# Products of constants on TensorE in about forty waits of an eight-block network, in place of two behind fetches and one behind a scatter

## The chip, the cores and the metric

The kernel runs on one core of a Trainium2 chip. TensorE (PE) multiplies matrices, VectorE (DVE), ScalarE (ACT) and GpSimd (POOL) work on elements, and SyncE (SP) issues most of the transfers. The metric is the time of one execution in microseconds (us); the median of three runs before the change is 659.25 us. TensorE's clock is granted at one of two levels, 1.2 and 2.4 GHz, which the profile writes as 0.5 and 1.0.

## What is computed

The input is x of 4 x 512 tokens with 128 features, and a context of 4 x 32 rows. Eight blocks are each added to x, each after a layer norm of its own without weights:

```python
x = x + L0_xattn(ln(x), ctx)     # decoder layer, 8 heads of 16, feed-forward of 512, three norms
x = x + L0_ffn(ln(x))            # top-1 experts, 8 of them, capacity 128, ReLU
x = x + L1_xattn(ln(x), ctx)     # 2 heads of 64
x = x + L1_ffn(ln(x))            # 16 slots attend to the tokens, 16 gated experts, tokens attend to the slots
x = x + L2_xattn(ln(x), ctx)     # one projection of 64
x = x + L2_ffn(ln(x))            # top-2 experts, 8 of them, capacity 640, exact GELU
x = x + L3_xattn(ln(x), ctx)     # 16 heads of 8
x = x + L3_ffn(ln(x))            # top-2 of 8 experts, all computed for every token, hidden size 256
```

A router is a product with a 128 x 8 matrix. For the experts with a capacity a running count over the tokens gives each token its place, and it is zero (or the token itself) beyond the capacity.

## The kernel before

The tokens stand in four quarters t = 0 to 3 of 512 tokens, each of C = 4 chunks of 128 tokens (B = 4 quarters). Lists SEQ0 to SEQ3 name the stages in order: statistics, normalization (`scale`), transposition (`turn`), projections, attention, the router and so on. `wavefront` runs such a list on every engine in the same order: in step s the quarter t does its stage s - t, quarter 3 first. So each engine's program is a fixed list, and semaphores hold an engine at a product until its operand is there. A wait holds up everything behind it on the same engine.

On PE, `turn` (L632) transposes the four chunks of a quarter with four products into one bank of PSUM once VectorE or ScalarE has written the normalized tokens; 12 such stages have the numbers k = 0 to 11, counted by `n["turn"]`. Further names of the steps below: `project` (L644), `up` and `down` of the first layer's feed-forward (L676, L686), `out_tokens` (L662) after an attention, `fscore` and `fout` of the attentions with folded weights (L781, L798), `router` (L809), `count` (L864 to L869) for the running count, `invert` (L880) for the list of tokens by place, `placed` for the experts with a capacity (turns L1030, hidden layer L1052 or L963 to L965 in three products of high and low parts, second layer L1069), `whole_expert` (one expert of the second such layer computed for all tokens), `slot_experts` (L1135 to L1169) and `mixture` for the last experts (hidden layer L963 to L965, gate's bias L1126, second layer L1112).

`keep_busy(bank, times)` (L956 to L959) is a helper that runs products of two constants, a bf16 128 x 128 matrix of ones and a triangle that is repeated four times, 512 columns wide, into a bank whose content is not needed. It ran in three places: 14 times after PE had waited for the first quarter of the rows that come back from memory, behind each of the two expert layers with a capacity, and 9 times (`BUSY // 2 + 2`) after the wait for the scattered tokens of the second one (`sent`). The two constants are cast to bf16 by VectorE in its `heads` stage.

Of the kernel before, what the change touches and what calls it, by code (L numbers as in the profile page):

```python
# [31 lines left out]
P = 128  # L32
B = 4
# [71 lines left out]
BUSY = 14  # L105
# [113 lines left out]
def build(nc, ins, out):  # L219
    ctx = ExitStack()  # L220
    with ctx:
# [383 lines left out]
        def _(pe):  # L605
            mm = nc.tensor.matmul
            n = dict(turn=0, proj=0, smax=0, att=0, blk=0, g=0, h=0, normed=0, after_average=0, mix=0)
            source = {"xn": xn, "xs": xs}
            wq = {"L0q": W("L0q"), "Dk": W("Dk"), "CBq": W("CBq"), "L3q": W("L3q")}
# [3 lines left out]
            def turn(src, width, affine, fold):  # L613
                k = n["turn"]
                n["turn"] += 1
                normed = None if n["after_average"] else n["normed"] - 1
                n["after_average"] = 0

                def stage(t):

                    pe.wait_ge(tok_ready, 4 * k + t + 1)
                    if normed is not None:
                        pe.wait_ge(tok_act, 4 * normed + t + 1)
                    if k == 0 and t == 0:
                        pe.wait_ge(ld_c, 16)
                    if k == 0 and t == B - 1:

                        pe.wait_ge(k_sb, 1)
                        pe.wait_ge(v_sb, 1)
                    for c in range(width if src == "soft" else C):  # L630
                        from_ = big[:, 0, t, cols(c)] if src == "soft" else source[src][:, C * t + c, 0:width]
                        last = nc.tensor.transpose(ps[2 * t][:, cols(c)], from_, ident)  # L632
                    last.then_inc(turned, 1)
                return stage
# [12 lines left out]
            def out_tokens(name):  # L647
                w = wout[name]
                width = w.shape[0]
                k = n["turn"] - 1  # L650

                mixed_k = n["mix"] - 1

                def stage(t):
                    if name in ("L0o", "CBo", "L3o"):
                        pe.wait_ge(mixed, 4 * mixed_k + t + 1)
                    else:
                        pe.wait_ge(xT_ready, 4 * k + t + 1)
                    if name == "L0so":
                        pe.wait_ge(fused, 1)  # L660
                    for c in range(C):
                        last = mm(ps[2 * t + 1][:, cols(c)], xT[0:width, t, cols(c)], w, start=True, stop=True)  # L662
                    last.then_inc(out_mm, 1)
                return stage
# [191 lines left out]
            def count(name):  # L856
# [3 lines left out]
                def stage(t):  # L860
                    pe.wait_ge(oh_ready, 4 * k + t + 1)
# [12 lines left out]
            def invert():  # L874

                def stage(t):
                    pe.wait_ge(idx_ready, t + 1)
                    pe.wait_ge(named_ready, t + 1)
                    for c in range(C * t, C * t + C):
                        last = mm(ps[1][:, 0:2 * E], rank_hot[:, c, :], named[:, c, :, :].rearrange("p a b -> p (a b)"),  # L880
                                  start=c == 0, stop=c == B * C - 1)
                    if t == B - 1:
                        last.then_inc(inv_mm, 1)
                return stage
# [11 lines left out]
            def keys():  # L896
                def stage(t):
                    if t == 0:
# [7 lines left out]
                        daverage=daverage, count=count, invert=invert, scale=scale)  # L906
# [49 lines left out]
            def keep_busy(bank, times):  # L956

                for _ in range(times):
                    mm(bank[:, :], ones[:, :], bc(tri[:, :], [P, C, P], [1]), start=True, stop=True)  # L959

# [6 lines left out]
            def whole_expert(loaded):  # L967

                pe.wait_ge(loaded, 32 * E)
                pe.wait_ge(split, 8)  # L970

# [26 lines left out]
            def placed(name, k, loaded, bias, prepares):  # L998
# [3 lines left out]
                if name == "m2":  # L1002
                    pe.wait_ge(idx_ready, 2 * B)
                    count_second()
                    pe.wait_ge(idx_ready, 2 * B + 1)
# [8 lines left out]
                if name == "m2":  # L1014
                    pe.wait_ge(sent, SENT)
                    keep_busy(ps[7], BUSY // 2 + 2)
# [68 lines left out]
                if name == "m0":  # L1085
                    fold_values()

            def mixture(w, F, loaded, bias):

                FC = F // P  # L1090
                pe.wait_ge(oh_ready, 2 * B + 2)
# [28 lines left out]
                pe.wait_ge(loaded, 32 * E)  # L1120
                pe.wait_ge(gT_sb, 1)
# [11 lines left out]
            def slot_experts():  # L1133
                pe.wait_ge(att_ready, B)
                mm(ps[0][:, 0:D], attT[:, :], W("Do"), start=True, stop=True).then_inc(slot_mm, 1)  # L1135
                pe.wait_ge(slot_rows, 1)
# [11 lines left out]
                for i in range(2 * SE):  # L1148
# [5 lines left out]
                    elif i % 3 == 2:  # L1154
                        last.then_inc(ey_use, 1)
                pe.wait_ge(slot_rows, 3)
# [18 lines left out]
            pe.wait_ge(back[0], 16)  # L1175
            keep_busy(ps[2], BUSY)
# [4 lines left out]
            pe.wait_ge(back[0], 16 * 3)  # L1181
            keep_busy(ps[2], BUSY)
# [197 lines left out]
        def _(dve):  # L1380
# [275 lines left out]
            def keys():  # L1656
                def stage(t):
                    if t == 0:
                        dve.wait_ge(ld_r, 32)
                        prepared("L0")  # L1660
                return stage

            def heads():
                def stage(t):
                    if t == B - 1:
# [3 lines left out]
                        v.tensor_copy(tri[:, :], K("tri"))  # L1669
                        v.tensor_copy(ones[:, :], K("ones"))  # L1670
# [554 lines left out]
```

## Time and profile before

| What | Value |
|---|---|
| median of three runs | 659.25 us (657.8 to 661.18) |
| profiled execution | 659.0 us, its span 657.2 us |
| mean granted clock of TensorE | 0.823 |
| PE busy | 521.1 us (79%) |
| DVE, ACT, POOL busy | 354.1, 228.1 and 247.2 us |
| chain that ended last, by engine | PE 58%, DVE 21%, POOL 8%, issue 6%, DMA 4%, ACT 3% |

The busy time of PE includes what it takes at the low clock. The chain that ended last is followed back from the last instruction, at each step to what released it. A stretch is read with its granted clock beside the busy time of the engines.

### The profile page before, as it was taken

Reading aid. Unit: us, or ns where it says so; the run is one execution under the profiler, and the core shown is the slowest. Engines: PE = TensorE matmul, PEld = TensorE weight load, DVE = VectorE, ACT = ScalarE, POOL = GpSimd, SP = SyncE. Lnnn points to the kernel's source line nnn. Section 1 sums busy time; section 2 is a strip of 40 time slices with the busy share of each in tenths; the row PEclk is TensorE's granted clock in tenths of the full one; section 3 lists DMA queues with packets and bytes.
Section 4 is the critical chain, followed back from the end, with each engine's and each line's share of the span. In section 5 each row is a group of like instructions: output and inputs, shape, how many; then the busy total and the mean of one; then the engine's idle time right before and its main releaser. Section 6 shows DMA issues by size and latency. Waiting matters only on the chain.

```text
span 657.2 us, 8941 instructions
## 1 busy us (share of the span) xinstructions
PE 521.1 (79%) x3168; PEld 397.7 (61%) x3168; DVE 354.1 (54%) x1142; ACT 228.1 (35%) x435; POOL 247.2 (38%) x363
## 2 busy tenths in 40 slices
PE   3696992688589566895878959995499678999997
PEld 3443482677365333444667939995253366999997
DVE  4679339643896521289874134532775963333334
ACT  3631732223336310432343206330155144444441
POOL 4841868254434010284337742556380160000000
PEclk9789796569758967697557969998679867999999
DMA  8997600110800019800001122210900000000002
GB/s 290 330 140 172 234 1 16 49 36 29 305 0 1 0 59 263 247 9 0 1 13 53 48 73 59 75 39 22 256 1 1 0 1 0 1 1 1 1 1 64
DMA packets 63052, 47.57 MB, mean 72 GB/s; under 512 B 6150, under 2 KB 54869, under 8 KB 62880
## 3 DMA queue, kind: packets, MB, share of 16 engines
q1 hardware_dynamic: 59920, 41.54, 23.6%
q0 software_dynamic: 2656, 4.88, 2.4%
q10 hardware_dynamic: 432, 0.59, 0.3%
q8 instruction: 25, 0.41, 0.3%
q14 instruction: 19, 0.16, 0.1%
HBM read 34.75 MB, written 12.82 MB: 72 GB/s over the span
## 4 chain that ended last, share of the span: by engine, by line
PE 58%; DVE 21%; POOL 8%; issue 6%; DMA 4%; ACT 3%; SPq 0%; POOLq 0%; ACTq 0%; DVEq 0%
PE ps L1112 9%; PE ps L1069 6%; DVE st L1428 4%; POOL tok L2048 4%; PE ps L963 4%; PE ps L964 3%; PE ps L965 3%; PE ps L632 3%; DVE rz L1515 3%; PE ps L644 3%; PE ps L743 3%; PE ps L676 2%; PE ps L686 2%; PE ps L809 2%; DVE x L1795 2%
## 5 line engine op out<-in xcount | busy, mean ns | idle before, releaser
L1812 DVE SCALAR_TENSOR_TENSOR x<-ps,gate,x 128x128 f32<-128x128 f32 x128 | 36.0, 344 | 63.1 <-PE ps L1112 63.1
L632 PE MATMUL ps<-con,xn 128*128 128x128 f32 x144 | 35.7, 397 | 39.7 <-DVE xn L1444 32.4
L1112 PEld LDWEIGHTS ps<-moe_w,big 128*128 128x128 f32 x512 | 63.2, 196 | 4.1 <-issue 1.5
L1351 ACT ACTIVATE big<-ps,col 128x512 f32<-128x512 f32 x64 | 44.0, 688 | 59.5 <-PE ps L965 58.8
L1112 PE MATMUL ps<-moe_w,big 128*128 128x128 f32 x512 | 63.6, 280 | 0.0
L2124 POOL DMA_INDIRECT res<-qT,dest x43 | 42.1, 979 | 47.8 <-DVE qT L1787 40.5
L1286 ACT ACTIVATE xn<-x,negmean,rstd 128x128 f32<-128x128 f32 x56 | 24.6, 485 | 99.6 <-POOL negmean L1944 99.6
L1939 POOL TENSOR_SCALAR rstd<-mv 128x4 f32<-128x4 f32 x44 | 10.6, 242 | 123.4 <-DVE mv L1431 122.3
L632 PEld LDWEIGHTS ps<-con,xn 128*128 128x128 f32 x144 | 24.9, 205 | 52.3 <-DVE xn L1444 51.4
L1942 POOL TENSOR_TENSOR rstd<-rstd,half 128x4 f32<-128x4 f32 x44 | 46.0, 1046 | 0.0
L1515 DVE RECIPROCAL rz<-ps 128x512 f32<-128x512 f32 x12 | 40.1, 3345 | 9.6 <-PE ps L762 9.4
L1069 PE MATMUL ps<-moe_w,big 128*128 128x128 f32 x344 | 40.8, 275 | 0.0
L1336 ACT ACTIVATE big<-ps 128x320 f32<-128x320 f32 x56 | 23.5, 441 | 48.7 <-PE ps L965 48.5
L1069 PEld LDWEIGHTS ps<-moe_w,big 128*128 128x128 f32 x344 | 39.6, 192 | 0.1
L2048 POOL DMA_INDIRECT tok<-r,to_slot x32 | 31.4, 981 | 18.1 <-DVE to_slot L1589 9.2
L1787 DVE COPY qT<-ps 128x128 f32<-128x128 f32 x43 | 12.6, 292 | 41.8 <-PE ps L1069 29.7
L965 PE MATMUL ps<-qTR,moe_r 128*128 128x512 f32 x80 | 33.3, 417 | 0.0
L662 PE MATMUL ps<-sq,xT 128*128 128x128 f32 x128 | 20.6, 313 | 15.4 <-DVE xT L1517 15.4
L662 PEld LDWEIGHTS ps<-sq,xT 128*128 128x128 f32 x128 | 17.8, 217 | 23.7 <-DVE xT L1517 22.0
L1428 DVE BATCH_NORM_STATS2 st<-x 128x6 f32<-128x128 f32 x128 | 27.9, 281 | 6.4 <-DMA x<-in_x 5.4
L963 PE MATMUL ps<-qTR,moe_r 128*128 128x512 f32 x64 | 29.0, 452 | 2.0 <-DVE oh L1577 2.0
L959 PE MATMUL ps<-tri,ones 128*128 128x512 bf16 x37 | 13.8, 548 | 19.5 <-DMA big<-res 14.8
(310 smaller groups left out, 1195.2 us busy)
## 6 DMA issues: line engine op xcount, KB each, us to landing
ring<-in_ew SPq DMA_DIRECT2D x21, 256.0 KB, 5.1
moe_w<-in_m0w SPq DMA_DIRECT2D x16, 256.0 KB, 6.2
moe_w<-in_m2w SPq DMA_DIRECT2D x16, 256.0 KB, 5.8
big<-res SPq DMA_DIRECT2D x12, 256.0 KB, 4.5
moe_w<-in_ew SPq DMA_DIRECT2D x11, 256.0 KB, 5.3
tok<-zero SPq DMA_DIRECT2D x1, 2580.0 KB, 28.2
ring<-in_ewg SPq DMA_DIRECT2D x9, 256.0 KB, 5.1
big<-tok SPq DMA_DIRECT2D x7, 322.5 KB, 3.2
```

The source lines that it names most:

```text
L632: last = nc.tensor.transpose(ps[2 * t][:, cols(c)], from_, ident)
L662: last = mm(ps[2 * t + 1][:, cols(c)], xT[0:width, t, cols(c)], w, start=True, stop=True)
L963: mm(o, high, x_high_, start=True, stop=False)
L965: mm(o, low, x_high_, start=False, stop=True).then_inc(h_mm, 1)
L1069: last = mm(o, hid[:, i % 2, f, cols(b)], moe_w[:, e, 512 + P * f:512 + P * f + P], start=f == 0, stop=f == 3 and bias is None)
L1112: last = mm(ps[7 - i % 2][:, cols(c)], big[:, f, i % B, cols(c)], w[:, e, F + P * f:F + P * f + P], start=f == 0, stop=f == FC - 1)
L1351: A(big[:, f, i % B, :], ps[(i * FC + f) % 6][:, :], fn, bias=V(bias, e * FC + f)).then_inc(h_act, 1)
L1428: i = v.bn_stats(st[:, C * t + c, :], d[:, C * t + c, :])
L1515: link(v.reciprocal(rz[:, :], ps[2 * t + 1][:, :]))
L1942: g_.tensor_tensor(rstd[:, tt], rstd[:, tt], half[:, :], ALU.pow).then_inc(rstd_ready[t], 1)
L2048: g_.indirect_dma_start(out=tok_d[name], out_offset=bass.IndirectOffsetOnAxis(ap=to_slot[:, j:j + 1], axis=0), in_=xs[:, j % (B * C), :], ...
L2124: g_.indirect_dma_start(out=res_d[name], out_offset=bass.IndirectOffsetOnAxis(ap=dest[:, at:at + 1], axis=0), in_=ysb[:, i % 2, cols(b)], ...
```

## The change

The helper is moved to the head of PE's program and is called in many more places, each time just ahead of a wait, with a number of products that is written down for each place. The 14 products behind the two fetches go, and with them the waits for `back[0]`. The table `FILL_TURN` gives the numbers ahead of the transposes, by the turn's number k and the quarter t; for k of 6 and 9 PE first waits until VectorE has written that quarter's statistics, which a new stage `stats` on PE counts. Further places: 18 ahead of the last quarter's output product of three attentions, 3 ahead of each quarter's count and 2 ahead of the inversion of quarters 1 to 3, 9 and 6 and 20 and then 15 in the second expert layer, 18 and 36 at the end of the two expert layers, 12 and 10 in the slot experts, 8 and 3 in the last layer. The two casts of the constants move from VectorE's `heads` stage to its `keys` stage, ahead of the key and value copies.

```diff
-BUSY = 14
+FILL_TAIL = 18
+FILL_TURN = {1: (6, 4, 4, 0), 2: (0, 5, 2, 0), 3: (36, 8, 0, 0), 4: (20, 7, 5, 0), 6: (5, 3, 0, 0),
+             7: (0, 5, 0, 0), 9: (6, 4, 0, 0), 10: (34, 12, 4, 4), 11: (0, 5, 0, 0)}
...
+            def keep_busy(bank, times):
+
+                for _ in range(times):
+                    mm(bank[:, :], ones[:, :], bc(tri[:, :], [P, C, P], [1]), start=True, stop=True)
+
+            def stats(added, dst):
+                n["stats"] += 1
...
+                    if k in FILL_TURN and FILL_TURN[k][t]:
+
+                        if k in (6, 9):
+                            pe.wait_ge(var_ready[t], k_stats)
+                        keep_busy(ps[2 * t], FILL_TURN[k][t])
                     pe.wait_ge(tok_ready, 4 * k + t + 1)
...
                     if name in ("L0o", "CBo", "L3o"):
+                        if t == B - 1:
+
+                            keep_busy(ps[0], FILL_TAIL)
                         pe.wait_ge(mixed, 4 * mixed_k + t + 1)
...
+                    keep_busy(ps[2 * t], 3)
                     pe.wait_ge(oh_ready, 4 * k + t + 1)
...
+                    if t:
+                        keep_busy(ps[2 * t + 1], 2)
                     pe.wait_ge(idx_ready, t + 1)
...
                 pe.wait_ge(split, 8)
+                keep_busy(ps[6], 9)
...
                 if name == "m2":
+                    keep_busy(ps[7], 6)
                     pe.wait_ge(idx_ready, 2 * B)
...
                 if name == "m2":
+                    keep_busy(ps[7], 20)
                     pe.wait_ge(sent, SENT)
-                    keep_busy(ps[7], BUSY // 2 + 2)
+                    keep_busy(ps[7], 15)
...
                 if name == "m0":
                     fold_values()
+                keep_busy(ps[2], FILL_TAIL if name == "m0" else 2 * FILL_TAIL)
...
                 FC = F // P
+                pe.wait_ge(x_low, 1)
+                keep_busy(ps[0], 8)
                 pe.wait_ge(oh_ready, 2 * B + 2)
...
                 pe.wait_ge(loaded, 32 * E)
+                keep_busy(ps[7], 3)
                 pe.wait_ge(gT_sb, 1)
...
                 mm(ps[0][:, 0:D], attT[:, :], W("Do"), start=True, stop=True).then_inc(slot_mm, 1)
+                keep_busy(ps[2], 12)
                 pe.wait_ge(slot_rows, 1)
...
+                keep_busy(ps[2], 10)
                 pe.wait_ge(slot_rows, 3)
...
             placed("m0", 0, ld_m0, b2m0, [])
-            pe.wait_ge(back[0], 16)
-            keep_busy(ps[2], BUSY)
             wavefront(make, SEQ1)
...
             placed("m2", 1, ld_m2, None, ["L3"])
-            pe.wait_ge(back[0], 16 * 3)
-            keep_busy(ps[2], BUSY)
             wavefront(make, SEQ3)
```

PE's program around the routers and counts of the first expert layer. In the rows before, L809 is the router, L632 the transposes of the fourth quarter, and L864 to L869 the first quarter's count (`tri`, `ones` and `oh` are bf16; `xT` is the transposed quarter, `con` holds the identity):

```order
L809 MATMUL ps<-sq,xT 128x8 x4
L632 MATMUL ps<-con,xn 128x128 x4
L809 MATMUL ps<-sq,xT 128x8 x4
L864 MATMUL ps<-tri,ones 128x128
L866 MATMUL ps<-oh,tri 128x32
L869 MATMUL ps<-oh,ones 128x24
L869 MATMUL ps<-oh,ones 128x16
L869 MATMUL ps<-oh,ones 128x8
L809 MATMUL ps<-sq,xT 128x8 x4
L866 MATMUL ps<-oh,tri 128x32
```

The same place now, from the router of the third quarter to the count of the second; L615 is the helper, L828 the router, L884 to L889 the count:

```order
L828 MATMUL ps<-sq,xT 128x8 x4
L615 MATMUL ps<-tri,ones 128x512 x3
L884 MATMUL ps<-tri,ones 128x128
L886 MATMUL ps<-oh,tri 128x32
L889 MATMUL ps<-oh,ones 128x24
L889 MATMUL ps<-oh,ones 128x16
L889 MATMUL ps<-oh,ones 128x8
L828 MATMUL ps<-sq,xT 128x8 x4
L615 MATMUL ps<-tri,ones 128x512 x3
L886 MATMUL ps<-oh,tri 128x32
```

Three products stand ahead of each count now, the first three of them also ahead of the last quarter's router, which follows the first count on PE.

PE's program from the end of the second expert layer into the turns of layer 3. Before, L1069 is the second layer of an expert, L959 the helper, L632 the transposes and L644 the projection:

```order
L1069 MATMUL ps<-moe_w,big 128x128 x40
L959 MATMUL ps<-tri,ones 128x512 x14
L632 MATMUL ps<-con,xn 128x128 x8
L644 MATMUL ps<-xT,sq 128x512
L632 MATMUL ps<-con,xn 128x128 x4
```

The same place now; L1089 is the second layer of an expert, L648 the transposes and L660 the projection:

```order
L1089 MATMUL ps<-moe_w,big 128x128 x40
L615 MATMUL ps<-tri,ones 128x512 x70
L648 MATMUL ps<-con,xn 128x128 x4
L615 MATMUL ps<-tri,ones 128x512 x12
L648 MATMUL ps<-con,xn 128x128 x4
L660 MATMUL ps<-xT,sq 128x512
L615 MATMUL ps<-tri,ones 128x512 x4
L648 MATMUL ps<-con,xn 128x128 x4
```

The helper's 14 products after the fetch have become 36 and 34 that wait for nothing, and 12, 4 and 4 stand ahead of the transposes of the other quarters. In all the helper's products in the program go from 37 to 400.

## Rows read from the trace of the kernel before

**Rows 1.** The page: span, PE's busy time and share, granted clock in 40 slices (tenths).
```profile
span 657.2 us, 8941 instructions
...
PE 521.1 (79%) x3168; PEld 397.7 (61%) x3168; DVE 354.1 (54%) x1142; ACT 228.1 (35%) x435; POOL 247.2 (38%) x363
...
PEclk9789796569758967697557969998679867999999
```

**Rows 2.** Stretches at half clock: length, busy PE, PEld, DVE, ACT, POOL, PEclk, DMA, GB/s.
```profile
105.10:142.70 37.60, 21.60 (x142) 19.32 (x143) 25.91 (x101) 8.94 (x21) 20.91 (x33) 0.50 0.14 39
...
303.10:354.30 51.20, 38.90 (x210) 32.98 (x211) 39.12 (x182) 18.13 (x40) 22.63 (x39) 0.50 0.04 14
...
531.80:545.40 13.60, 11.24 (x42) 10.21 (x43) 7.60 (x27) 7.00 (x14) 6.45 (x7) 0.50 0.01 2
...
sum 215.10, PE 151.37 PEld 115.02 DVE 133.29 ACT 63.82 POOL 91.06; mean PE 12.61 PEld 9.59 DVE 11.11 ACT 5.32 POOL 7.59
```

**Rows 3.** The same view of two stretches, before the clock fell in the second.
```profile
210.00:231.00 21.00, 12.32 (x59) 7.69 (x58) 11.16 (x33) 8.37 (x20) 0.00 (x0) 1.00 0.00 0
...
528.40:531.80 3.40, 1.45 (x12) 1.38 (x12) 3.30 (x19) 2.65 (x7) 2.05 (x6) 1.00 0.00 0
```

**Rows 4.** PE in order of time: start, us, instruction, [idle before <- what ended it].
```profile
64.49 1.86 PE L662 MATMUL ps<-sq,xT 128*128 128x128 f32 x7 [4.72 <-DVE xT L1517]
...
69.32 1.10 PE L632 MATMUL ps<-con,xn 128*128 128x128 f32 x4 [1.31 <-DVE xn L1444]
...
110.86 1.11 PE L632 MATMUL ps<-con,xn 128*128 128x128 f32 x4 [9.50 <-DVE xn L1444]
...
125.81 0.21 PE L866 MATMUL ps<-oh,tri 128*128 128x32 bf16 x1 [1.20 <-DVE oh L1577]
...
470.94 1.12 PE L632 MATMUL ps<-con,xn 128*128 128x128 f32 x4 [2.72 <-DVE xn L1444]
...
529.61 0.64 PE L632 MATMUL ps<-con,xn 128*128 128x128 f32 x4 [1.31 <-DVE xn L1444]
...
541.09 0.79 PE L963 MATMUL ps<-qTR,moe_r 128*128 128x512 f32 x1 [1.97 <-DVE oh L1577]
```

**Rows 5.** The chain that ended last: start us, us, engine, tile and line.
```profile
70.42 1.71 PE ps L676 x2
...
75.91 8.59 PE ps L676 x20
...
122.70 1.73 PE ps L809 x8
...
257.24 5.68 DMA moe_w<-in_ew
...
382.57 4.00 PE ps L959 x9
...
394.86 0.27 PE ps L964
...
400.39 0.15 PE ps L965
...
486.98 6.10 DVE mx L1469 x10
...
554.57 3.71 PE ps L1112 x16
...
560.10 1.78 PE ps L1112 x16
```

**Rows 6.** The fillers alone (line 959) in a stretch at full clock.
```profile
467.00:468.20 1.20, 1.20 (x6) 0.37 (x4) 1.00 1.18 304
```

**Rows 7.** PE's waits: engine and line <- releaser: us in total, times, longest.
```profile
PE ps L880 <- DVE rank_hot L1610: 2.8, 4, 0.8
```

**Rows 8.** VectorE in order of time, two waits for PE's scores.
```profile
180.72 0.42 DVE L1490 TENSOR_TENSOR big<-ps,madd_t 128x256 f32<-128x256 f32 x1 [1.02 <-PE ps L781]
...
316.54 0.29 DVE L1490 TENSOR_TENSOR big<-ps,madd 128x128 f32<-128x128 f32 x1 [0.78 <-PE ps L781]
```

More of the change, by code:

```diff
@@ L606, in _ @@
             mm = nc.tensor.matmul
-            n = dict(turn=0, proj=0, smax=0, att=0, blk=0, g=0, h=0, normed=0, after_average=0, mix=0)
+            n = dict(turn=0, proj=0, smax=0, att=0, blk=0, g=0, h=0, normed=0, after_average=0, mix=0, stats=0)
             source = {"xn": xn, "xs": xs}
+            def keep_busy(bank, times):
[3 more added lines that the diff above has]
+                n["stats"] += 1
             wq = {"L0q": W("L0q"), "Dk": W("Dk"), "CBq": W("CBq"), "L3q": W("L3q")}
@@ L617, in turn @@
                 n["after_average"] = 0
+                k_stats = n["stats"]
                 def stage(t):
+                    if k in FILL_TURN and FILL_TURN[k][t]:
+                        if k in (6, 9):
+                            pe.wait_ge(var_ready[t], k_stats)
+                        keep_busy(ps[2 * t], FILL_TURN[k][t])
                     pe.wait_ge(tok_ready, 4 * k + t + 1)
@@ L905, in _ @@
                         mix=mix, fscore=fscore, fsoft=fsoft, fout=fout, router=router, values=values, dscore=dscore, dturn=dturn,
-                        daverage=daverage, count=count, invert=invert, scale=scale)
+                        daverage=daverage, count=count, invert=invert, scale=scale, stats=stats)
             def prepare(name, keys):
@@ L954, in count_second @@
                 last.then_inc(cum_mm, 1)
-            def keep_busy(bank, times):
-                for _ in range(times):
-                    mm(bank[:, :], ones[:, :], bc(tri[:, :], [P, C, P], [1]), start=True, stop=True)
             def product(o, high, low, x_high_, x_low_):
@@ L1659, in stage @@
                         dve.wait_ge(ld_r, 32)
+                        v.tensor_copy(tri[:, :], K("tri"))
+                        v.tensor_copy(ones[:, :], K("ones"))
                         prepared("L0")
@@ L1668, in stage @@
                         v.tensor_copy(neg[0:16, :], neg_in).then_inc(negs, 1)
-                        v.tensor_copy(tri[:, :], K("tri"))
-                        v.tensor_copy(ones[:, :], K("ones"))
                 return stage
```

## The prediction, made before the changed kernel was run

> **What bounds the kernel now.** I read the page first. TensorE (PE) is busy for 521.1 of the 657.2 us of the span, but the line of granted clocks is far from full in many of its 40 slices [rows 1]. So I asked next for the stretches in which the clock stands at half, 1.2 GHz instead of 2.4: those of a few us and more add up to 215.1 us, a third of the span, and in them PE is busy for 151.4 us [rows 2]. The two longest lie around the routers: 37.6 us from 105.1 and 51.2 us from 303.1, with VectorE (DVE) about as busy as PE. The reader is to see there that PE at half speed is one of two near-equal engines, so that a faster PE soon meets the other one. A further view shows that waits alone don't lose the clock: from 210 to 231 PE is busy for only 12.3 of 21 us and the granted clock is 1.00 all along; from 528.4 to 531.8 it is 1.00 too, but with little busy time, and the stretch after it is at half [rows 3]. Last I read PE's own waits with their ends [rows 4] and the chain that ended last [rows 5], to see which pieces at half clock stand on it.
>
> **What is added.** 400 products of 128x512 bf16 constants stand in the program in place of 37. At half clock nine of them took 4.00 us on the chain, 0.44 each [rows 5]; at the full clock six lie in 1.20 us, about 0.20, and half of 0.44 is 0.22, which I use [rows 6]. 400 times 0.22 is 88 us of PE time, and PE is idle for 657.2 - 521.1 = 136 us, so at the full clock they fit in sum. What matters is each place: they stand ahead of the wait in PE's order, so whatever overruns delays the waiting product and all that is queued behind it on PE, the first of which are the transposes whose copies ScalarE and VectorE wait for. The two casts that DVE now does earlier are two small copies moved from one place to another of the same queue; I take 0, bounds -0.3 to +0.3.
>
> **The change part by part**, against the profiled execution of 659.0 us (span 657.2; the median of three runs, 659.25, is 0.25 above it).
>
> (a) End of the first attention. The wait is 4.72 us [rows 4]; 18 fillers take 4.0 and hide under it. Then 5 take 1.1 under a wait of 1.31. If the clock holds, a set of four transposes takes 0.64 instead of 1.10 and a 128x512 fp32 product 0.86 (two records; 20 records took 8.59) instead of 1.71 [rows 4, 5]. Up to 75.91, where the clock is full again, this would be two transposes and two products, 2.6 us; VectorE's own steps between the tokens' quarters eat about half. I take -1.2 (bounds +0.9, where the 5 run at 0.44 and last 2.2 instead of 1.31, and -2.6).
> The stretch with the clock at 1.00 from 210 holds transposes and large products mixed, so it does not tell them apart [rows 3]. The Trainium skill, TensorE: Matmul & The Clock Gate, section "Part 4: PE-mode transpose", says that the full clock does not engage for transposes, since they don't count as busy in the same way; by that rule fillers alone would have to hold the clock in (a) and (f), both would come to 0, and the sum below would be 651.4.
>
> (b) Routers and counts of the first expert layer. A wait of 9.50 us gets 36 fillers, 7.9 us. But then come three quarters with no filler, whose narrow router products show PE busy; it is such a stretch, transposes and routers only, after which the clock fell to half at 531.8 [rows 3]. So I expect half clock from about 118 on. There 3 fillers now stand ahead of the last router where no wait was: 1.3 us. The other 15 stand ahead of counts and inversions: 15 x 0.44 = 6.6 us for waits that were 1.20 ahead of a count, no more than that ahead of the second, and 2.8 in four waits for rank_hot [rows 4, 7]: 5.2 at most, so 1.4 over. That is 2.7 us at the worst end; at the full clock the 18 take 4.0, all hidden but 0.7, and the routers (1.73 for eight records at half [rows 5]) would fall by some 0.8 each, -2.5 at the best end. I take +1.3, nearer the worst, since the clock is likely at half.
>
> (c) Folded attention of layer 1 and what follows. The 38 fillers (18 and 20) take 8.4 us where PE now waits and then runs 14 after the fetch. VectorE stood idle for 1.02 us for PE's scores [rows 8]; that goes. It is then bound by itself until the projections at 195.8, of which one takes 1.71, being a 128x512 product as in (a); at full clock two of them and their transposes give 2.6 less, of which the normalization lets about 1.3 through. -2.3 (bounds +1, the fillers ahead of these turns at half clock, to -3.4).
>
> (d) Folded attention of layer 2 and its router. VectorE's idle time ahead of the last scores is 0.78 us [rows 8], and there are two more such waits: I take -1.0. The router stage is as in (b), but only its first 3 fillers can matter (GpSimd's scatters bind afterwards) and 10 fillers stand just ahead of it, so I take -1.0 (bounds +3 and -2.1). Together -2.0.
>
> (e) Start of the second expert layer. After the scatter 15 fillers replace 9: 3.3 us at full clock instead of 4.00. The first groups' products go from 0.27 to 0.15 each, as the rows before and after the clock's rise show [rows 5], 15 of them: -1.8. Two sets of five transposes give 0.8 (by the 0.46 of a set of four they would give 1.1; VectorE's copies stand between them). Together -3.3. PE alone binds from there to the end of the layer. Bounds: +2.6 (15 x 0.44 = 6.6 against 4.00, nothing back) and -3.6.
>
> (f) Attention of layer 3. 70 fillers take 15.4 us and end before the wait ahead of the first turn ends, which was 2.72 us after fillers that began late [rows 4]. From 479 to 486.98, where VectorE takes over with its maxima for 6.10 us [rows 5], two transpose sets and a projection and a half at full clock give 2.2, less what 4 fillers take and VectorE withholds: -1.4 (bounds +2.5, 12 fillers at half clock being 5.3 us for a wait like the one ahead, and -2).
>
> (g) Last layer. 8 fillers stand ahead of the first product, whose wait was 1.97 us [rows 4]. The routers just before leave the clock at half, so they take 3.5: +1.5. Later the clock fell again at the bias products, and sixteen second-layer products took 3.71 instead of 1.78 [rows 5]; with the products next to them 3.8 us are at stake there. Three fillers stand in that gap; I take three quarters, -2.8. Together -1.3 (bounds +1.5 and -6).
>
> (h) Slot experts: their products at full clock give time back, but the chain then goes through a weight transfer of 5.68 us [rows 5] and the queue behind it: 0.
>
> Sum: -1.2 + 1.3 - 2.3 - 2.0 - 3.3 - 1.4 - 1.3 = -10.2; 659.0 - 10.2 = 648.8, so 649. The likely spread of the terms is about 6 either way: 643 to 655.
>
> **Rivals.**
> 1. *The clock stays full nearly everywhere.* For it: between the new fillers few waits are over 1 us. Against: the routers, above. Then (b) is -2.5 instead of +1.3, (c) and (d) another 3, the first experts' products of layer 0 some 2, (g) another 3: about -22, so 637.
> 2. *The fillers run at 1.2 GHz and overrun.* Their numbers fit the waits at 0.22 each; where the clock has fallen before them they take 0.44. Place by place: (a) +0.9, (b) +2.7, the router of layer 2 +1.3, (e) +2.6, (f) +2.5, (g) +1.5, together 11.5; the clock that they bring back returns about 5 ((e)'s products and (g)'s later ones): +6.5, so 665. It decides once more than about half of these places begin at half clock. For it: PE came out of the wait of 9.50 us at half clock [rows 2, 4], and the fillers leave a part of each wait empty. Against: the largest waits are covered from their start.
> 3. *The clock is not what the time hangs on*: VectorE, GpSimd and the transfers take over within each stage, since VectorE is the busier engine in one of the two long stretches [rows 2]. Then gains like (a), (c), (d) and (f) vanish, (e) pays for (b) and (g): 657.
> Half clock covers 215 of 657 us here [rows 2]. The Trainium skill's page TensorE: Matmul & The Clock Gate, section "Part 1: The HAM clock gate", puts the penalty of the ramp at under 1% of a typical kernel; by that the change could not bring more than 6.6 us, 652.4 (an estimate from the page), and this trace speaks for more.
>
> **How the numbers follow.** My forecast 0.46 (643 to 655), rival 1 0.19, rival 3 0.20, rival 2 0.15. Below 636 and above 662 I leave about 2 in 10 together: 636 to 662. What a measurement tells from no change is about 0.5%, 3.3 us. Faster by more: the forecast, rival 1 and a fifth of rival 3, 0.69; within: most of rival 3 and a little of rival 2, 0.17; slower: 0.14.
>
> **What would show it.** Right: a granted clock of 1.00 from 101 to about 116 and from 160 to 185, half again in both router stages; the transposes from 60 to 75 us taking 0.64; the first products of the second expert layer at 0.15; VectorE without idle time ahead of the folded scores. The count stage longer than before, not shorter, shows (b). Wrong: fillers of 0.44 in most places and PE's waits behind them gone (rival 2); full clock with VectorE's or GpSimd's share of the chain grown by what PE's lost (rival 3); full clock in the router stages (rival 1).

## The result and the profile after

The changed kernel takes 653.71 us (median of 32 runs, 648.75 to 657.35); the kernel before, timed beside it, 657.85 (653.13 to 662.04). The ratio is 0.9945, interval 0.9927 to 0.9962: 4.1 us faster. The forecast was 649, so 10.2 us faster by its sum. The direction was right; of the 10.2 us, 4.1 came.

First the page of the changed kernel: span, PE's busy time, the granted clock in 40 slices, and the chain that ended last by engine.

```profile
span 650.6 us, 9664 instructions
...
PE 564.8 (87%) x3531; PEld 404.1 (62%) x3531; DVE 354.3 (54%) x1142; ACT 226.4 (35%) x435; POOL 246.5 (38%) x363
...
PEclk9999899579969989599669999999999978999999
...
PE 53%; DVE 22%; POOL 10%; issue 6%; DMA 5%; ACT 3%; SPq 0%; POOLq 0%; ACTq 0%; DVEq 0%
```

Beside [rows 1] the mean clock rose from 0.823 to 0.927. The stretches at half clock add up to 98.0 us now (some of the longer ones, columns as in [rows 2]):

```profile
115.00:129.00 14.00, 12.46 (x78) 9.34 (x79) 7.60 (x40) 3.31 (x7) 3.24 (x10) 0.51 0.15 44
...
258.40:275.50 17.10, 12.23 (x84) 7.51 (x84) 2.47 (x6) 3.59 (x5) 4.57 (x7) 0.50 0.69 202
...
312.90:323.30 10.40, 9.72 (x40) 7.09 (x40) 8.00 (x34) 3.55 (x11) 0.85 (x3) 0.51 0.00 0
330.00:343.80 13.80, 13.80 (x87) 9.78 (x88) 7.97 (x47) 4.12 (x9) 3.27 (x5) 0.51 0.01 5
527.90:538.40 10.50, 9.94 (x41) 7.94 (x41) 4.55 (x16) 4.30 (x10) 6.59 (x8) 0.51 0.00 1
...
sum 98.00, PE 87.08 PEld 63.00 DVE 52.76 ACT 28.22 POOL 31.67; mean PE 7.92 PEld 5.73 DVE 4.80 ACT 2.57 POOL 2.88
```

What is left at half clock are the routers, where PE is busy nearly all the time, parts of the attentions with folded weights, and, the longest, the slot experts around a weight transfer. The 215.1 us of [rows 2] leave out short stretches that the 98.0 count; by the mean clocks half clock took 232 us of the span before and 96 now. So some 136 us of half clock became full clock or went, and the time fell by 4. PE's part of the chain fell from 58% of 657.2 to 53% of 650.6 us, by 36 us; VectorE's grew by 5, GpSimd's by 12 and the transfers' by 6, each within some 6 us, as the shares are whole per cents.

To see where, the end of the same instruction was taken in two traces, on all four engines, and the difference followed through the program. The table gives what each stage adds to it against the first trace of the kernel before (us; negative is shorter; times of that trace; each column is one execution). "Second" is another profiled execution of the same kernel; the last two columns are experiments told below. Where two stages meet, some tenths, at 385 us a whole one, go to either by the instruction that is taken as the end.

| Stage | forecast | changed | changed, second | before, second | narrow products | best version |
|---|---|---|---|---|---|---|
| to 60 | 0 | 0.0 | -0.1 | +2.1 | +1.3 | -0.1 |
| to 101, (a) | -1.2 | -0.9 | -0.9 | -0.9 | -0.9 | -0.9 |
| to 143, (b) | +1.3 | +1.2 | +1.1 | 0.0 | -0.1 | -2.6 |
| to 172, rows come back | 0 | +0.9 | +0.2 | +0.6 | 0.0 | +0.1 |
| to 202, (c) | -2.3 | -2.0 | -2.2 | +0.5 | -0.5 | -2.2 |
| to 230.5, slots' attention | 0 | +0.4 | +2.0 | 0.0 | 0.0 | +0.4 |
| to 275, (h) slot experts | 0 | +0.1 | -0.8 | -4.4 | +0.2 | -1.9 |
| to 385, (d) | -2.0 | +1.3 | +1.3 | -0.4 | -0.3 | -1.1 |
| to 430, (e) | -3.3 | -3.3 | -3.2 | -1.1 | -0.4 | +0.4 |
| to 521, (f) | -1.4 | -1.4 | -1.2 | -0.3 | +0.5 | -1.5 |
| to the end, (g) | -1.3 | -2.9 | -2.5 | -0.1 | 0.0 | -4.5 |
| sum | -10.2 | -6.6 | -6.4 | -4.1 | -0.3 | -13.9 |

The chain that ended last in the changed kernel, at pieces of (b), (d), (e) and (g) (start us, us, what):

```profile
121.59 1.29 PE ps L615 x3
...
334.93 1.29 PE ps L615 x3
...
336.31 1.73 PE ps L828 x8
...
383.38 3.41 PE ps L615 x15
...
395.59 0.14 PE ps L981
...
549.11 3.37 PE ps L1135 x16
```

Three products of constants stand on the chain ahead of the last router (L828) of either expert layer, 1.29 us each time; no wait was there. The products of L981, 0.27 before [rows 5], take 0.14.

### The profile page after: what moved, and what is told of

Its sections match the earlier page's. It is cut to its first block, busy times and chain, and to the rows that moved or that the text cites. A ratio compares the mean times of both kernels' runs of the same rounds, so it can differ in the third digit from the quotient of the medians.

```text
span 650.6 us, 9664 instructions
## 1 busy us (share of the span) xinstructions
PE 564.8 (87%) x3531; PEld 404.1 (62%) x3531; DVE 354.3 (54%) x1142; ACT 226.4 (35%) x435; POOL 246.5 (38%) x363
## 3 DMA queue, kind: packets, MB, share of 16 engines
q0 software_dynamic: 2656, 4.88, 2.4%
## 4 chain that ended last, share of the span: by engine, by line
PE 53%; DVE 22%; POOL 10%; issue 6%; DMA 5%; ACT 3%; SPq 0%; POOLq 0%; ACTq 0%; DVEq 0%
PE ps L1135 9%; PE ps L1089 6%; POOL tok L2070 4%; DVE st L1450 4%; PE ps L980 3%; PE ps L981 3%; PE ps L982 3%; DVE rz L1537 3%; PE ps L762 3%; PE ps L705 2%; POOL rstd L1964 2%; PE ps L695 2%; DVE x L1817 2%; PE ps L828 2%; PE ps L648 2%
## 5 line engine op out<-in xcount | busy, mean ns | idle before, releaser
L615 PE MATMUL ps<-tri,ones 128*128 128x512 bf16 x400 | 102.7, 407 | 3.6 <-DVE to_slot L1611 1.6
L615 PEld LDWEIGHTS ps<-tri,ones 128*128 128x128 bf16 x400 | 40.1, 104 | 49.1 <-issue 10.0
L648 PE MATMUL ps<-con,xn 128*128 128x128 f32 x144 | 27.5, 323 | 29.4 <-DVE xn L1466 19.9
L648 PEld LDWEIGHTS ps<-con,xn 128*128 128x128 f32 x144 | 18.8, 164 | 41.7 <-DVE xn L1466 41.0
L1089 PE MATMUL ps<-moe_w,big 128*128 128x128 f32 x344 | 40.8, 275 | 0.0
L1089 PEld LDWEIGHTS ps<-moe_w,big 128*128 128x128 f32 x344 | 39.6, 192 | 0.1
L982 PE MATMUL ps<-qTR,moe_r 128*128 128x512 f32 x80 | 31.5, 394 | 0.0
L1491 DVE TENSOR_REDUCE mx<-ps 128x16 f32<-128x512 f32 (+1 forms) x32 | 20.4, 680 | 14.7 <-PE ps L729 14.7
L980 PE MATMUL ps<-qTR,moe_r 128*128 128x512 f32 x64 | 27.8, 434 | 0.0
```

What stands on the lines that cost most here:

```text
L980: mm(o, high, x_high_, start=True, stop=False)
L982: mm(o, low, x_high_, start=False, stop=True).then_inc(h_mm, 1)
L1089: last = mm(o, hid[:, i % 2, f, cols(b)], moe_w[:, e, 512 + P * f:512 + P * f + P], start=f == 0, stop=f == 3 and bias is None)
```

## The experiments

All times are medians, of 12 runs up to e6 and for after_again, e8 and e9, of 6 for the others; "before" is the kernel before in the same group of runs. Its median moves by up to 2 us from group to group, so a difference between runs of two groups is rough.

| Run | us | before | ratio (interval) |
|---|---|---|---|
| e1_no_first | 654.04 | 656.28 | 0.9947 (0.9919 to 0.9974) |
| e2_narrow | 658.53 | 656.28 | 1.0020 (0.9998 to 1.0043) |
| e3_first_nine | 656.29 | 656.28 | 0.9996 (0.9974 to 1.0017) |
| e4_none_at_router | 653.94 | 655.88 | 0.9965 (0.9943 to 0.9988) |
| e5_no_mixture | 655.79 | 655.88 | 0.9990 (0.9964 to 1.0016) |
| e6_m2_as_before | 656.31 | 655.88 | 1.0011 (0.9988 to 1.0035) |
| after_again | 653.88 | 655.88 | 0.9963 (0.9940 to 0.9985) |
| e7_router_waits | 647.40 | 656.74 | 0.9847 (0.9795 to 0.9898) |
| e8_slot_waits | 650.74 | 656.74 | 0.9900 (0.9869 to 0.9931) |
| e9_two_places | 653.83 | 656.74 | 0.9952 (0.9922 to 0.9982) |
| e10_more_waits | 645.34 | 656.74 | 0.9826 (0.9777 to 0.9875) |
| e8_again | 651.89 | 656.34 | 0.9930 (0.9905 to 0.9956) |
| e11_slot_no_router | 648.68 | 656.34 | 0.9882 (0.9857 to 0.9906) |
| e12_first_router | 646.35 | 656.34 | 0.9843 (0.9812 to 0.9874) |
| e13_second_router | 650.43 | 656.34 | 0.9896 (0.9871 to 0.9922) |

**What the clock is worth in all.**

```diff
-                    mm(bank[:, :], ones[:, :], bc(tri[:, :], [P, C, P], [1]), start=True, stop=True)
+                    mm(bank[:, 0:8], ones[:, :], tri[:, 0:8], start=True, stop=True)
```

> The changed kernel with all 400 products in place, but 8 columns wide instead of 512: the order, the waits and the casts are those of the change, PE's work in them nearly gone. Theory A (what the change brings comes from the clock in the local stretches, and the rest of the edit is neutral): the granted clock falls back to the level of the kernel before or below it, 0.80 to 0.83, and the time to 657 to 661, about that of the kernel before; the two 1.29 us pieces shrink to under 0.3, while the second expert layer's start, the folded layer 1 and the last layer lose what they had gained, 3.2, 2.0 and 2.9 us. Rival C (much of the gain comes from the edit's order, such as the casts moved and the wait for the fetch taken away, and not from the clock): 654 or less at a clock of 0.83.

Measured 658.53 at a clock of 0.821. Theory A holds: without most of PE's work in them the 400 products bring nothing; waits and casts alone are within what can be told from no change. The whole worth of the raised clock, with its costs, is about 4 us: 4.5 against e1 in the same group, which is the changed kernel but for one place, and 3.7 by the ratios 1.0020 here and 0.9963 of after_again.

**The kernel before, once more.**

> The kernel before, profiled once more. The 32 times of it reach from 653.1 to 662.0 us, so a single trace is one draw of that. Theory A (the executions differ in the stretches at half clock, where PE's pieces on the chain are long or short by when the clock falls and rises): the span differs from 657.2 by up to 4 us, and the difference comes up in a few steps at ends of such stretches, above all around 381 to 395, 456 to 484 and 521 to 559 us. Rival D (they differ in the transfers): the steps come where PE or VectorE waits for a transfer, around 143 to 167, 260 to 275 and 403 to 456.

Its span was 653.1, so 4.1 less than in the trace the forecast was made from. Both theories hit a part. The step lies between 230 and 275 us, where D put one, but what makes it is the clock, as A said. The chain of the second trace, then of the first (L849 are the last averages of the slots' attention):

```profile
232.93 3.47 PE ps L849 x16
...
257.68 5.36 DMA moe_w<-in_ew
...
263.08 1.12 PE ps L1165 x32
...
266.72 0.95 PE ps L917 x8
```

```profile
230.81 5.16 PE ps L849 x16
...
262.96 1.98 PE ps L1165 x32
...
267.84 1.81 PE ps L917 x8
```

PE came to the last averages 2.1 us later in the second execution. They ran at full clock there, 3.47 us instead of 5.16, which made up for most of that, so the weight transfer lands at 262.9 (257.24 + 5.68 in [rows 5]) and 263.0. Behind it the first execution ran at half clock until 275.8, the second only from 268.2 to 271.6. So the first trace was a long draw in this stage, and by 0.9 in (a) too, where every other trace of every kernel here, the narrow one included, is as short as the changed kernel's.

**The products ahead of the counts.** The first run of this kind missed its aim: the edit, `0 if t == B - 1 else 3`, took away the products ahead of the last count, not of the one at the router.

> The changed kernel without the 3 products ahead of the first count of each of the two expert layers with a capacity (the fourth quarter's count, which stands just ahead of the last router); everything else stays. Theory A (these products stand on the chain that ends last: in the trace of the changed kernel they are 1.29 us in each of the two layers, and the clock there is at half with or without them): 2.6 us faster than the changed kernel, about 651, ratio to the kernel before near 0.990, and the row of 3 products gone from the chain with nothing in its place. Rival B (they keep a part of the clock for the inversions and the products behind): no gain or a loss, 653 to 655, and a larger share of half clock from 120 to 145 and from 335 to 350 us.

654.04, no gain, and the 1.29 us row is still on the chain: the last count is not where they cost.

> The changed kernel with 9 products instead of 3 ahead of the first count of both expert layers. Theory A: each of the 6 more takes 0.43 at half clock and pushes the last router back by that much: 2.6 us in each layer, 5.2 together, about 659; if the clock rises in them, 0.22 each, 1.3 and 2.6 together, 656. Rival B (the clock that they hold pays for them): 653 or less, and the routers behind them at full clock.

The same place again, the last count, with 9: 656.29, 2.3 above e1, which has none there, and 2.4 above the 653.88 of the changed kernel in another group, which has 3. That is near what six more in each layer were expected to cost at full clock (2.6), though at another place than the one meant. Then the right ones:

```diff
-                    keep_busy(ps[2 * t], 3)
+                    keep_busy(ps[2 * t], 3 if t else 0)
```

> The run before on this left out the products ahead of the last count; this one leaves out the right ones: the changed kernel without the 3 products ahead of the first quarter's count, which stand just ahead of the last router in both expert layers with a capacity. Theory A (they are 1.29 us of the chain in each layer and bring nothing): 1.29 us less at the routers of either layer, 2.6 us in all, about 1.5 to 2.6 us below the changed kernel timed beside it. Rival E (VectorE's steps for the four quarters and the scatters behind them take it back, since VectorE was waiting for nothing else): the last router ends 1.29 us earlier, but the scatters begin at most 0.4 us earlier, and the time is that of the changed kernel.

653.94 against 653.88 of the changed kernel beside it. The time is that of rival E. In the trace (b) fell from +1.1 to 0.0 and (d) from +1.3 to +0.2, as A said, but against the second trace of the changed kernel the stage to 172 us was some 2 us and the start some 1 us longer, where nothing was edited. This pair did not settle it.

> The changed kernel once more, as the yardstick of the runs beside it and for a second trace. The kernel before, profiled twice, differed by 4.1 us in its span, nearly all of it between 231 and 275 us, where the slot experts wait for weight transfers. Theory D (that stage has a time of its own in each execution, whatever PE's clock): 652 to 655 in the median, and the second trace differs from the first by up to 4 us in that stage and by under 1 us anywhere else. Rival A (executions differ in the clock): the difference comes up elsewhere.

653.88. D was right on the time and on the stage that differs, but not on its cause: the second trace differs from the first by 1.6 us in the attention of the slots, and there by the clock.

**Two places, each as before.**

> The changed kernel without the 8 and the 3 products of the last layer (and so with its first product directly behind the routers). Theory A (the changed kernel's gain in this layer, 2.9 us in its trace, comes from these 11 products): 2.5 to 3 us above the changed kernel timed beside it, with the hidden layer's first products at 0.43 and the bias products at half clock again. Rival F (PE comes to this layer with another clock because of what the change does before it, and these 11 products take about as much as they give): within 1 us of the changed kernel, the first product 0.7 us earlier.

> The changed kernel with the start of the second expert layer as in the kernel before: 9 products behind the scatter, none of the 6 and 20 ahead of it. Theory A (the change gains 3.2 us there, as the traces show between 382 and 400 us, by the first products of 0.15 instead of 0.27 and the transposes): 3 us above the changed kernel timed beside it, with a stretch at half clock from about 380 to 394 us. Rival G (PE's gain there is given back at the gathers and the wait for the rows, which were next to the bound): within 1 us.

655.79 and 656.31, so 1.9 and 2.4 above after_again. Both are nearer theory A's sizes than its rivals', a little under the size in the traces. The chain of the last layer without its products, and of the expert layer's start as before:

```profile
540.60 0.42 PE ps L981
...
550.49 2.67 PE ps L1148 x4
...
553.22 3.75 PE ps L1134 x16
```

```profile
383.75 4.00 PE ps L615 x9
...
391.81 0.27 PE ps L980
```

The half-clock durations of [rows 5] are back, 3.75 and 0.27.

**These two places alone.** FILL_TURN empty, no other product but 9, 6, 20, 15, 8 and 3, and the 14 twice as in the kernel before.

> The kernel before with two parts of the change alone: the start of the second expert layer (9, 6, 20 and 15 products) and the last layer (8 and 3); every other added product is left out, the 14 behind the fetches are back, and 89 products stand in all. Theory I (these two places carry the net gain, and the gains and costs of the other 340 products cancel: -0.9 and -2.1 and -1.3 against +1.2 at the first routers, +1.3 at the second and about +1.5 in the attention of the slots): 652 to 654.5, the changed kernel's time. Rival J (the other places gain in sum): 655 to 657.

653.83: the whole change's time with 89 products instead of 400. Theory I holds. The other places bring nothing in sum that 12 runs can tell (within about 1 us), at a mean clock of 0.927 against 0.848 here. How the gain splits between the two places is not shown by this run: in its one trace the clock fell at the start of the expert layer all the same (twelve first products at 0.27), and only the last layer is shorter by what was added.

**The attention of the slots**, where no product was added by the change. PE in order of time, in the kernel before, then in the second trace of the changed one:

```profile
225.18 1.25 PE L840 MATMUL ps<-con,big 128*128 128x128 f32 x8 [1.99 <-DVE big L1555]
226.27 1.89 PE L849 MATMUL ps<-big,r 128*128 128x256 f32 x8
...
230.64 5.31 PE L849 MATMUL ps<-big,r 128*128 128x256 f32 x16
```

```profile
223.64 1.71 PE L859 MATMUL ps<-con,big 128*128 128x128 f32 x8 [1.99 <-DVE big L1577]
225.14 3.08 PE L868 MATMUL ps<-big,r 128*128 128x256 f32 x8
...
230.71 5.31 PE L868 MATMUL ps<-big,r 128*128 128x256 f32 x16
```

Same products and same wait of 1.99 us, but now the clock falls in it. Of eight traces of the changed kernel and its variants without products here, six show that; of four of kernels with few or narrow products (both of before, e2, e9) none. The edit puts 6 products into that wait and the next:

```diff
+                    if t == B - 1:
+                        keep_busy(ps[1], 6)
                     pe.wait_ge(dnorm[t], g + 1)
```

> The changed kernel with 6 products more ahead of each of the last two transposition waits of the attention of the slots (2.0 us each), a stage that got none. Theory H (the change made PE reach this stage at another moment, so that in most executions the clock now falls in it from about 224 to 227.5 us, which costs 1.6 us: transposes 1.71 instead of 1.25 and averages 2.88 instead of 1.74; neither trace of the kernel before has that stretch): the stretch is gone, the stage from 202 to 231 us takes what it took before, and the median falls by 1 to 1.6 us if the weight transfers behind it let it through. Rival D (the weight transfers of the slot experts set the end of that part anyway): the stretch is gone, the time that of the changed kernel within 0.5 us.

> The kernel with 6 products ahead of the last two transposition waits of the slots' attention once more, as the base of the three runs beside it, and a second trace of it. Theory H: no stretch at half clock between 220 and 230 us, the part from 202 to 231 us 0.4 us longer than in the kernel before and not 2.1, the median 650 to 652. If the first trace's missing stretch was chance, it is there again and the median is 653 to 654.

650.74 and 651.89, so 2 to 3 us below the changed kernel's 653.7 to 653.9. The second trace of it:

```profile
221.27 1.46 PE L615 MATMUL ps<-tri,ones 128*128 128x512 bf16 x6
223.43 1.25 PE L861 MATMUL ps<-con,big 128*128 128x128 f32 x8 [0.70 <-DVE big L1579]
224.51 1.89 PE L870 MATMUL ps<-big,r 128*128 128x256 f32 x8
...
228.89 3.62 PE L870 MATMUL ps<-big,r 128*128 128x256 f32 x16
```

The products leave 0.70 us of the wait and cost nothing; 3.08 is 1.89 again, and the last sixteen take 3.62 instead of 5.31. In all six traces with these products the stage is 0.4 longer than in the kernel before, never 2. Theory H holds, and the gain is larger than it said because of the sixteen, which ran at half clock in both traces of the changed kernel and in the first of the kernel before.

**The same on that base.**

> That base without the 3 products ahead of the first counts. On the changed kernel itself taking them out brought nothing in the median, though its trace had the 1.29 us less at the routers of both layers: the clock came back 2.2 us later in the first layer and the slots' attention lost its 2 us. Theory A (each is a cost of about 1.1 us on the chain, and was hidden by other losses): 1.5 to 2.5 us below the base. Theory E (given back at the first layer's clock and fetch, only the second layer's stays): 0.5 to 1 us below the base. Neither: the base's time.

648.68, 3.2 below e8_again. Now the products ahead of the last routers cost what the chain showed, 2 x 1.29, and a little more. Theory A; that e4 showed nothing stays unexplained beyond its other stages' losses.

**Waits ahead of the third turn.** In e12 `3: (36, 8, 6, 0)`, in e13 `9: (6, 4, 4, 0)`, both on e11.

> The run before it with 6 products in PE's wait of 1.65 us ahead of the third turn of the first layer's router. In the traces with all three places the transposes there took 0.63 instead of 1.09 and the routers 0.98 instead of 1.72, and the stage from 117 to 143 us was 2.6 us shorter than without them in the best case. Theory A (the first router stage is on the chain): 1.5 to 3 us below the run without them. Rival E (given back at the fetch behind the layer): within 0.5 us of it.

> As the run before it, but instead with 4 products in the wait of 1.09 us ahead of the third turn of the second layer's router. Theory A: 1.2 us (one turn and one router at full clock) to 2 us below the run without them, to be seen from 326 to 381 us and at the scatter behind. Rival K (GpSimd's scatters set the end of that stage: one of 0.97 us and 0.3 between, 32 in all): within 0.5 us, with the router earlier and the last scatter where it was.

PE's order in e11, then in e12, first layer's third and fourth turn and router:

```profile
117.33 0.89 PE L648 MATMUL ps<-con,xn 128*128 128x128 f32 x4 [1.65 <-ACT xn L1310]
118.00 1.71 PE L828 MATMUL ps<-sq,xT 128*128 128x8 f32 x8
119.57 1.09 PE L648 MATMUL ps<-con,xn 128*128 128x128 f32 x4
120.46 1.72 PE L828 MATMUL ps<-sq,xT 128*128 128x8 f32 x8
```

```profile
115.33 1.45 PE L615 MATMUL ps<-tri,ones 128*128 128x512 bf16 x6
117.13 0.63 PE L648 MATMUL ps<-con,xn 128*128 128x128 f32 x4 [0.34 <-ACT xn L1310]
117.59 0.98 PE L828 MATMUL ps<-sq,xT 128*128 128x8 f32 x8
119.04 0.63 PE L648 MATMUL ps<-con,xn 128*128 128x128 f32 x4 [0.46 <-ACT xn L1310]
119.50 1.47 PE L828 MATMUL ps<-sq,xT 128*128 128x8 f32 x8
```

With six products in a wait of 1.65 us two more turns, a router and a part of the next ran at full clock; of the waits for ScalarE 0.34 and 0.46 us are left. 646.35, 2.3 below e11: theory A. In the second layer the same idea gave 650.43, 1.7 above e11, which six runs each hardly tell from no difference (648.3 to 651.5 against 647.9 to 650.7). In its trace (d) is 0.4 shorter but (e) 1.5 longer: the clock fell from 386.0 to 389.5 us, at the start of the expert layer, where e11 had full clock. Neither theory saw that.

**Both together.**

> The changed kernel without the 3 products ahead of the first counts, and with 6, 4 and 4 products more in the wait ahead of the third turn of the three routers with a hard choice (FILL_TURN of 3, 9 and 11), where PE waited 1.65, 1.09 and 0.95 us in the trace of the changed kernel and the clock fell. Theory A (the routers are on the chain, and a router at full clock with its transposes takes half of 2.6 us): the clock holds for at least one more of four routers in each stage, 1.3 us each, 2 to 4 us below the changed kernel, 650 to 652. Rival E (what a router stage gains is given back at what follows, as the 1.29 us of each layer were when the 3 products went): 653 to 654.5, the gain to be seen at the last router's end but not behind the fetch of the first expert layer nor at the first scatter.

> The edits of the first two runs of this group together. Theory A with H: 3 to 5 us below the changed kernel, 649 to 651. Rivals D and E: 653 to 654.5. If the first two give a and b below the changed kernel, and they lie one behind the other on the chain, a + b.

647.40 (three turns, without the slots' products) and 645.34 (with them). The best version, e10, is 1.7% below the kernel before and 8.4 us below the changed one; six runs do not tell it from e12. In its trace the gain of (e) is missing (+0.4 in the table), as the clock fell there again. Its page:

```profile
span 643.3 us, 9704 instructions
...
PEclk9999899979979998698579989999899998999999
...
PE 51%; DVE 23%; POOL 10%; issue 6%; DMA 5%; ACT 3%; SPq 0%; POOLq 0%; ACTq 0%; DVEq 0%
```

## Why the prediction was wrong, step by step

**(d), the largest miss: -2.0 forecast, +1.3 measured.** The step "only its first 3 fillers can matter ... and 10 fillers stand just ahead of it, so I take -1.0" failed, and so did the -1.0 for VectorE's idle time. The 10 products did not carry the clock through the router: it was at half from 330.0 us, so the 3 took 1.29 on the chain, as in (b), and the +1.3 that rival 2 named for this router was the true value. The attention, forecast at -1.0, gave 0.1 or less. VectorE ahead of the folded scores, in the changed kernel:

```profile
310.85 0.29 DVE L1512 TENSOR_TENSOR big<-ps,madd 128x128 f32<-128x128 f32 x1
...
312.61 0.28 DVE L1512 TENSOR_TENSOR big<-ps,madd 128x128 f32<-128x128 f32 x1
...
316.06 0.29 DVE L1512 TENSOR_TENSOR big<-ps,madd 128x128 f32<-128x128 f32 x1 [1.27 <-PE ps L800]
```

Two of the waits went, but the third quarter's grew to 1.27 (its 0.78 stood in [rows 8]), since the clock was at half from 312.9 on.

**(h), 0 forecast, +0.5 and +1.2 with the stage ahead of it.** The weight transfer does stand on the chain, but it does not fix the end of the stage, as the 0 supposed: on the chain it begins behind PE's products and moves with them. In the changed kernel, then in the second trace of e8:

```profile
256.04 6.47 DMA moe_w<-in_ew
```

```profile
252.55 6.66 DMA moe_w<-in_ew
```

In the changed kernel it began 1.2 us earlier than in [rows 5] and took 0.8 longer; in e8 it landed 3.7 us earlier, with what was won ahead of it. That (h) itself came out near 0 was luck in this pair. Missing was the stage ahead, which has no added product and lost its clock; on e8 that proved to be worth 2 to 3 us. It was counted as untouched because nothing was added there. And behind the transfer the 32 products that wait for it took 1.98 us at half clock in every trace here (1.77 in e9) but the second of the kernel before, where they took 1.12 and the stage from there to 275 us was some 2.4 us shorter. No run put products into that wait.

**The yardstick.** The sum stood on one execution of 659.0 and three runs. The kernel before has a median of 655.9 to 657.9 over the groups, so 1.1 to 3.1 of the forecast's distance was never there to be gained; the changed kernel's two traces (652.4 and 652.6 us) lie 1.3 below its own medians. Seen against both kernels' medians, the 6.6 of the trace pair are 4.1. So of the 6.1 us that did not come 3.6 lie in the stages and 2.5 in the yardstick. (a)'s -0.9 belongs here and was luck: kernels without its products have it too, its 5 products took 2.34 us under the wait of 1.31, and the set of transposes behind them still 1.06. Some of (e) belongs here: the second trace of before has -1.1 in that stage, and undoing it cost 2.4 in the median, not 3.3.

**(g) was too small, and its terms were not the ones that came**: -1.3 forecast, -2.9 and -2.5 in the traces, 1.9 by e5. The first product came 0.7 us later, not 1.5, as the clock rose while the eight ran. The sum left out the hidden layer's products behind it, which took 0.23 instead of the 0.42 that e5 shows again: some -1.6. And the -2.8 at the bias products came as about -2.0: the clock fell there all the same, and the sixteen second-layer products took 3.37 us, against 3.71 before and 1.78 at full clock [rows 5].

**Right in kind and near in size**: (b) +1.3 against +1.2 and +1.1, (c) -2.3 against -2.0 and -2.2, (e) -3.3 against -3.3 and -3.2 in the traces, (f) -1.4 against -1.4 and -1.2. In (b) the text overlooked that the second quarter has 8 products, so two quarters had none; the clock fell in the wait of the first of them. In (e) PE did not bind alone: a fetch of 4.88 us stands on the chain up to 394.6 us. Of the marks, the full clock from 101 to 115 and from 160 to 183 came, the half clock in both router stages too, and 0.15 for the first products of the second expert layer; 0.64 for the transposes from 60 to 75 us came for the last two sets only, and VectorE kept a wait ahead of the folded scores in (d). The windows of the second trace for the first two:

```profile
101.00:115.00 14.00, 10.89 (x57) 5.56 (x55) 13.64 (x50) 3.77 (x9) 12.66 (x19) 1.00 0.12 35
...
160.00:183.00 23.00, 19.17 (x114) 11.92 (x114) 18.32 (x77) 6.21 (x15) 9.45 (x18) 1.00 0.66 224
```

**The rivals.** Rival 3, that other engines take over within each stage, came nearest in time (657) and holds for most of the places: e9 shows that some 340 of the products move nothing in sum. Rival 1's price for the first router stage, -2.5, came in e10 (-2.6 in its trace), but it needs the products of e7 and e12, which the change lacks. Rival 2's overrun is real at two places of 1.29 us and nowhere else of that size. The sum of 651.4, with nothing from (a) and (f), fails on (f), and sets of four transposes took 0.60 to 0.66 us at full clock, as in e12. The prediction cited the Trainium skill, TensorE: Matmul & The Clock Gate, section "Part 1: The HAM clock gate", for a ramp penalty under 1% of a typical kernel. The change's gain of 0.55% lies below that; e10's 1.7% (interval 1.25 to 2.23%) lies above, and the measurement decides.

**Open:** why the same wait loses the clock in some executions and not in others: in the slots' attention, and at the start of the second expert layer, where the clock fell in six of the fourteen traces that have the 15 products (e3, the first of e8, e9, e10, e12, e13), so that (e)'s 3.3 us came in the others only. Open with it is whether e13 is really slower than e11, and why e4 is no faster than the changed kernel.

## What to carry to other kernels

Put such products only into a wait that is seen in the trace, sized to end before it does at the clock that PE has there, and ahead of PE work that stands on the chain: two such places gave all of this change's gain, as far as the runs can tell, with 61 products, and two waits that had been passed over, in the slots' attention and ahead of the first router, gave about as much again. A product ahead of an operation that had no wait is paid in full. Judge the sum against many runs, or against two traces of the unchanged kernel, since one execution can be off by as much as the change brings.

## What the hardware showed that was not expected

- A stage that the edit does not touch can lose the clock: with the same wait of 1.99 us the averages of the slots' attention took 3.08 instead of 1.89 us, in six of eight traces.
- The clock differs between executions of one program: around the weight transfer the kernel before ran at half clock for 20.5 us from 255.3 in one trace and for 6.8 us from 254.5 and 3.4 from 268.2 in the other. The Trainium skill, TensorE: Matmul & The Clock Gate, section "Part 1: The HAM clock gate", says that the number of slow products differs from run to run; the traces agree, and here it happens in the middle of a kernel.
- 400 products of 8 columns, one after another in the same waits, left the mean clock at 0.821; of 512 columns they gave 0.927.
